# Attention of a two-layer decoder: maxima in two pairs of PSUM banks, the output side behind them, the last weight pieces in the next group

## The chip, the cores and the metric

The kernel runs on one core of one Trainium2 chip. The metric is the time of the whole program on the device in microseconds (us); lower is better.

## The reference

The input x has 4 sequences of 1024 tokens and 256 features (32 tiles of 128 rows). A context of 77 tokens stands beside each sequence. Two layers follow each other, each with a cross-attention of 16 heads of 16 features and a feed-forward part, both behind a layer norm and scaled by a gate:

```
x = x + tanh(g_xattn[0]) * cross_attention_0(layernorm(x), ctx)
x = x + tanh(g_ffn[0])   * ternary_ffn(layernorm(x))            # weights rounded to -1, 0, 1; activations to 8 bits
x = x + tanh(g_xattn[1]) * cross_attention_1(layernorm(x), ctx)
x = x + tanh(g_ffn[1])   * mixture_of_8_experts_top_2(layernorm(x))

cross_attention: q = x Wq, k = ctx Wk, v = ctx Wv; softmax(q k^T / 4) v, per head; then Wo and a bias
```

## The kernel before

The four parts run one after the other. The change lies in the attention, which runs once per layer. It works in **groups** of 512 queries (4 tiles): 8 per layer, two per sequence, named i in a layer and gi over both. All heads of a group are worked through in 10 **slots** (n = 0 to 9), each with some 8/5 heads times 77 keys on 128 partitions (slots 4 and 9 are shorter, 104 partitions).

Numbers are kept exact by splitting each operand into an upper half-precision half and a lower one. For slot n of a group there is:

- *score product* n (TensorE, lines 544 to 547), into PSUM bank 0 or 1; its last matmul subtracts the maximum of the head;
- *exponential* n (ScalarE, two passes, lines 856 and 859), once in half and once in full precision;
- *subtraction* n, full minus half: on GpSimd (line 1640) for slots 0, 1, 2, 3, 5, 7, 9, on VectorE (line 1187) for 4, 6, 8;
- *value product* n (TensorE, line 561), which waits for subtraction n and adds into banks 2 and 3.

On TensorE slot n is: score product n + 2, jobs "before", value product n, jobs "behind". The jobs belong to the groups around. For the next group: transposes of x and the *query product* (line 467 on, banks 4 and 5), then eight *maxima*: matmuls over all keys (line 493, a pair of banks each) which VectorE reduces (line 1112), their transposes (line 502) and a copy by ScalarE (line 896). For the group after the next, VectorE makes statistics and the *normalization* (four instructions of line 1095 and a cast, line 1097), and GpSimd the *lower half of x* (line 1609). For the group before, the *output side*: GpSimd makes the lower context (line 1613) and adds the bias (line 1617), TensorE transposes both halves of the context (line 449, banks 6 and 7), ScalarE copies the upper (line 900) and VectorE the lower (line 1137), TensorE makes two *projections* (line 527, banks 6 and 7), and VectorE adds them to x (line 1143). At the end of a group VectorE divides by the sums (`attend(gi, 1)`) and casts the context.

In the same slots a part of the experts' weights is split for later: each group takes one chunk in four *weight pieces*, scaled and cast by ScalarE (lines 881 and 884) and subtracted by GpSimd (line 1658); SP loads and stores the chunks.

Which slot a job stands in is written in one table, SLOTS. For TensorE place p means slot p // 2, before the value product if p is even and behind it if odd; for the other engines the number is the slot. Inside a group only one pair of banks (4 and 5, WF) is used for the maxima, so a maximum's matmuls wait for the reduction of the maximum before. In the first group of a layer, ahead of the slots, the maxima use that pair and banks 6 and 7 (WT) in turn.

Of the kernel before, what the change touches and what calls it, by code (L numbers as in the profile page):

```python
# [23 lines left out]
GT = 4  # L24
GN = GT * P
NG = NT // GT
KC = D // P
# [38 lines left out]
SLOTS = {  # L66
    "pe": {"xh": 0, "xl": 0, "q0": 1, "q1": 1, "max": (5, 6, 7, 8, 9, 10, 11, 12), "mt": 16, "ch": 10, "cl": 11, "p0": 14, "p1": 16},
    "act": {"x": 0, "q0": 2, "q1": 2, "c": 7, "mt": 9, "late": {1: ((0, 0),), 3: ((1, 0), (0, 1)), 4: ((1, 1), (0, 2)), 5: ((1, 2), (0, 3)), 6: ((1, 3),)}},
    "dve": {"x": 1, "q0": 3, "q1": 3, "max": (3, 3, 3, 4, 4, 5, 6, 7), "stats": 1, "attend": 4, "c": 6, "out": 9, "norm": 6},
    "pool": {"c": 4, "rsqrt": 4, "bias": 5, "x": 7, "late": {6: (0, 1), 8: (2, 3)}, "lo": (0, 1, 2, 3, 5, 7, 9)},  # L70
}


def build(nc, x, ctxT, g_att, g_ffn, attn_w, attn_bcol, attn_brow, fw1, fb1, fw2, fb2,
          wr, ew1, eb1, ew2, eb2, c32, c16, ind, selk, count, out):
    es = ExitStack()
    with es:
# [114 lines left out]
        LP = 4  # L192
# [215 lines left out]
        def _(pe):  # L408
# [43 lines left out]
            def query_jobs(l, i, b, par, first=False):  # L452
# [28 lines left out]
                def max_scores(n, other=False):  # L481

                    base_ = WT if other and n % 2 else WF

                    def run():
                        t, g = n // KC, n % KC
                        if n == 0:
                            pe.wait_ge(sem("qhi_ready"), KC * (gi + 1))
                            pe.wait_ge(sem("qlo_ready"), KC * (gi + 1))
                        else:  # L490
                            after(pe, "max_done", GT * KC * gi + n - (1 if other else 0))
# [12 lines left out]
                return x_hi, x_lo, q0, q1, [max_scores(n, first) for n in range(GT * KC)], max_t  # L504

            def out_jobs(l, i):
# [3 lines left out]
                def c_hi():  # L510
                    pe.wait_ge(sem("chi_ready"), gi + 1)
                    transposes(WT, cs[0]).then_inc(sem("cT_ps"), 1)
# [53 lines left out]
            def weight_sums():  # L566

                pe.wait_ge(sem("w_sums"), 1)
                T.matmul(ps[:, 7, 0:2], onef, wsm[:, 0:2], start=True, stop=True).then_inc(sem("w_tot"), 1)
# [15 lines left out]
            def slots(front, back):  # L585
# [4 lines left out]
                at = SLOTS["pe"]  # L590
# [14 lines left out]
            def batch(l, b, first=False, last=False):  # L605
                before, behind = slots(query_jobs(l, 2 * b + 1, b, 1), None if first else out_jobs(l, 2 * b - 1))
                if first and l == 0:
                    behind.setdefault(5, []).append(weight_sums)
# [4 lines left out]
            def attention(l):  # L613
# [3 lines left out]
                xh, xl, q0, q1, mxs, mt = query_jobs(l, 0, 0, 0, first=True)  # L617
# [405 lines left out]
        def _(dve):  # L1023
# [84 lines left out]
            def maxima(gi, n, other=False):  # L1108
                t, g = n // KC, n % KC
                bank = WT if other and n % 2 else WF  # L1110
# [724 lines left out]
```

## Time and profile before

| | us |
|---|---|
| median of 3 runs | 1260.23 |
| the runs | 1257.39 to 1270.21 |
| the profiled execution | 1262.43 |
| its span, first to last instruction | 1260.5 |
| busy in the span: TensorE, VectorE, ScalarE, GpSimd | 1034.8, 889.0, 579.2, 672.2 |
| mean granted TensorE clock | 0.918 |

The profile is of one execution. Its own time is 1.9 us more than its span, and 2.2 us above the median. Engines are named PE (TensorE), PEld (its weight loads), DVE (VectorE), ACT (ScalarE), POOL (GpSimd) and SP. Matmuls are pipelined: a row's duration reaches past the start of the next, so how long a job takes TensorE is read from start to start. A row "[1.14 <-POOL area L1640]" says that the engine was idle for 1.14 us and that an instruction of that line on GpSimd ended it.

### The profile page before, as it was taken

What the parts mean: (1) busy time and instruction counts of PE and PEld (TensorE: products, weight loads), DVE (VectorE), ACT (ScalarE), POOL (GpSimd) and SP (SyncE); (2) the same over time, 40 slices, a digit from 0 to 9 for tenths busy, and PEclk for the clock granted to TensorE, in tenths of its full rate; (3) what the DMA queues carried; (4) which work ended last, traced back from release to release, by engine and by line L of the source; (5) the groups of instructions that cost most, each with busy time, mean ns of one, the idle gap of its engine ahead of it and who ended that gap; (6) DMA issues with size and microseconds to landing.
All of it is one profiled execution on the core that took longest, in us unless ns stands there. A gap on an engine that the chain in (4) does not pass through costs nothing.

```text
span 1260.5 us, 28518 instructions
## 1 busy us (share of the span) xinstructions
PE 1034.8 (82%) x9367; PEld 747.9 (59%) x9428; DVE 889.0 (71%) x2037; ACT 579.2 (46%) x1083; POOL 672.2 (53%) x584
## 2 busy tenths in 40 slices
PE   5778888866878776788888753699999999999996
PEld 3344555443444443345555452588888888888885
DVE  5787887756888758778777696556666666666663
ACT  3345655636877773455666531132223332223331
POOL 5357776765656544476677710134454545454543
PEclk9779999988989887899999965599999999999998
DMA  9002112013111100012111158122323223323231
GB/s 305 1 17 72 35 35 68 18 38 116 51 51 34 51 1 34 1 35 89 64 51 52 68 181 258 60 35 40 49 42 48 47 37 50 51 44 50 41 43 18
DMA packets 55965, 74.99 MB, mean 59 GB/s; under 512 B 11154, under 2 KB 44308, under 8 KB 55764
## 3 DMA queue, kind: packets, MB, share of 16 engines
q1 hardware_dynamic: 38420, 46.13, 11.4%
q0 software_dynamic: 15168, 19.50, 9.6%
q10 hardware_dynamic: 2304, 8.39, 2.0%
q8 instruction: 46, 0.75, 0.2%
q14 instruction: 27, 0.22, 0.1%
HBM read 48.69 MB, written 27.13 MB: 60 GB/s over the span
## 4 chain that ended last, share of the span: by engine, by line
PE 50%; DVE 23%; POOL 11%; issue 6%; ACT 6%; DMA 3%; SPq 1%; POOLq 0%; another core or an unknown queue 0%; ACTq 0%; DVEq 0%
PE ps L779 17%; PE ps L793 16%; DVE WE L1112 5%; POOL area L1640 3%; POOL WE L1609 2%; PE ps L493 2%; PE ps L657 2%; DVE area L1187 2%; DVE WE L1095 2%; PE ps L561 1%; PE ps L767 1%; POOL WE L1691 1%; PE ps L544 1%; ACT WE L931 1%; ACT area L856 1%
## 5 line engine op out<-in xcount | busy, mean ns | idle before, releaser
L1002 ACT ACTIVATE X<-ps,b1t 128x256 f32<-128x256 f32 x312 | 131.0, 471 | 335.4 <-PE ps L779 335.4
L1750 POOL DMA_INDIRECT out<-area x78 | 129.8, 1665 | 206.0 <-DMA out<-area 115.1
L779 PE MATMUL ps<-area,WE 128*128 128x256 f16 x1872 | 216.4, 276 | 5.6 <-DVE area L1492 3.4
L793 PE MATMUL ps<-WE,X 128*128 x1872 | 210.6, 273 | 0.0
L779 PEld LDWEIGHTS ps<-area,WE 128*128 x1872 | 183.6, 99 | 35.1 <-issue 11.0
L793 PEld LDWEIGHTS ps<-WE,X 128*128 128x128 f16 x1872 | 181.5, 98 | 20.4
L1640 POOL TENSOR_TENSOR area<-WE,area 128x512 f16<-128x512 f32 (+1 forms) x112 | 134.7, 1204 | 88.9 <-ACT WE L859 87.1
L856 ACT ACTIVATE area<-ps 128x512 f16<-128x512 f32 (+1 forms) x160 | 96.3, 602 | 108.8 <-remote 71.2
L1742 POOL DMA_INDIRECT area<-rows,area x82 | 83.8, 1022 | 95.2 <-DVE area L1528 60.4
L1112 DVE TENSOR_REDUCE WE<-ps 128x8 bf16<-128x616 f32 x128 | 101.3, 797 | 38.7 <-PE ps L493 38.1
L561 PE MATMUL ps<-WE,area 128*128 128x51 f16 (+1 forms) x1920 | 77.4, 187 | 47.0 <-DVE area L1187 23.1
L561 PEld LDWEIGHTS ps<-WE,area 128*128 128x128 f16 (+1 forms) x1920 | 68.1, 97 | 74.7 <-DVE area L1187 32.0
L1511 DVE TENSOR_TENSOR X<-X 128x512 f16<-128x512 f32 x156 | 108.1, 693 | 5.4
L1507 DVE CAST X<-X 128x512 f16<-128x512 f32 x156 | 66.8, 428 | 50.5 <-ACT X L1002 45.2
L859 ACT ACTIVATE WE<-ps 128x512 f32<-128x512 f32 (+1 forms) x160 | 96.3, 602 | 10.3 <-DVE area L1187 9.5
L657 PE MATMUL ps<-area,WE 128*128 128x512 f32 x128 | 69.0, 666 | 33.8 <-POOL WE L1704 33.8
L493 PE MATMUL ps<-WE 128*128 128x308 f16 x256 | 60.8, 324 | 28.3 <-DVE WE L1112 24.7
L1521 DVE COPY area<-area 128x1 int32 (+1 forms) x78 | 12.0, 154 | 80.1 <-PE ps L793 72.5
L544 PE MATMUL ps<-WE 128*128 128x512 f16 (+1 forms) x160 | 64.7, 404 | 2.2 <-ACT WE L896 1.8
L545 PE MATMUL ps<-WE 128*128 128x512 f16 (+1 forms) x160 | 64.2, 402 | 0.0
L546 PE MATMUL ps<-WE 128*128 128x512 f16 (+1 forms) x160 | 63.8, 399 | 0.0
L1187 DVE TENSOR_TENSOR area<-WE,area 128x512 f16<-128x512 f32 (+1 forms) x48 | 55.5, 1155 | 6.2 <-ACT WE L859 6.1
(226 smaller groups left out, 1960.9 us busy)
## 6 DMA issues: line engine op xcount, KB each, us to landing
area<-ew SPq DMA_DIRECT2D x24, 512.0 KB, 4.0
WE<-late ACTq DMA_DIRECT2D x16, 512.0 KB, 6.7
WE<-ew SPq DMA_DIRECT2D x8, 512.0 KB, 4.5
late<-WE SPq DMA_DIRECT2D x8, 512.0 KB, 3.0
late<-area SPq DMA_DIRECT2D x8, 512.0 KB, 2.8
out<-X SPq DMA_DIRECT2D x8, 512.0 KB, 4.6
rows<-area SPq DMA_DIRECT2D x8, 512.0 KB, 4.9
X<-x SPq DMA_DIRECT2D x3, 1024.0 KB, 11.5
```

Source lines behind the costliest of these rows:

```text
L493: last = T.matmul(ps[:, base_ + h, 0:4 * NK], qT[:, par, 0, g, t * P:(t + 1) * P], KB[:, b, 0, g, h * 4 * NK:(h + 1) * 4 * NK], start=True ...
L561: last = T.matmul(o, PP[0:rows, (NSLOT * par + n) % NPB, a, t * P:(t + 1) * P], V[0:rows, b, n, w * 3 * VW:(w + 1) * 3 * VW], start=c == 0 ...
L657: T.matmul(ps[:, HB[t % 2] + h, :], diag[:, t % 2, :], fb1c[:, h * 512:(h + 1) * 512], start=True, stop=False)
L779: last = T.matmul(ps[:, H1 + q, (m % 2) * ST:(m % 2 + 1) * ST], lw, xsT[:, par, w, c, :], start=n == 0, stop=n == 5)
L793: last = T.matmul(ps[:, YB2[s_], 0:D], hid[:, par, w, m * ST + s_ * P:m * ST + (s_ + 1) * P], rw, start=n == 0, stop=n == 3 * MC - 1)
L856: A.activation(PP[0:rows, (NSLOT * par + n) % NPB, 0, :], src, ACT.Exp, scale=HD ** -0.5 / WS)
L859: A.activation(PT[0:rows, n % 2, :], src, ACT.Exp, scale=HD ** -0.5 / WS).then_inc(sem("p_ready"), 1)
L1002: last = A.activation(gel[:, q, v * ST:(v + 1) * ST], ps[:, 1 + q, v * ST:(v + 1) * ST], ACT.Gelu, bias=b1t[:, bass.ds(e * MC + 2 * q + v, ...
L1112: V_.tensor_reduce(mx[:, t, g * HG:(g + 1) * HG], ps[:, bank:bank + 2, 0:4 * NK].rearrange("p a (h k) -> p a h k", k=NK), AX.X, ALU.max, n ...
L1511: V_.tensor_tensor(hid[:, par, 1, q * 512:(q + 1) * 512], gel[:, q, :], hid[:, par, 0, q * 512:(q + 1) * 512], ALU.subtract).then_inc(sem( ...
L1640: G.tensor_tensor(PP[0:rows, buf, 1, :], PT[0:rows, n % 2, :], PP[0:rows, buf, 0, :], ALU.subtract).then_inc(sem("plo_pool"), 1)
L1750: G.indirect_dma_start(out, bass.IndirectOffsetOnAxis(ap=scatter_now[:, par, s_:s_ + 1], axis=0), yb[:, par, s_, :], None, bounds_check=B ...
```

## The change

All of it is in the attention.

- Every group's maxima use banks 4 and 5 and banks 6 and 7 in turn. A maximum's matmuls wait for the reduction of the last but one.
- Banks 6 and 7 belong to the output side as well, so this comes behind the maxima: the context's transposes wait until all maxima of the next group are reduced, and the second maximum waits for the additions to x of an earlier group. In the table the transposes go from places 10 and 11 to 13 and 15, the projections from 14 and 16 to 18 and 19. The last group of a layer has no maxima beside it and keeps the old places (`pe_last`, `c_last`).
- The maxima stand closer: places 5 to 10 on TensorE in the stead of 5 to 12, slots 3 to 5 on VectorE in the stead of 3 to 7. Their transposes go from place 16 to 13 and ScalarE's copy from slot 9 to 7.
- VectorE copies the lower context in slot 8 in the stead of 6, and adds the projections to x after the group's last division and cast.
- GpSimd's third and fourth weight pieces go from slot 8 to slot 0 of the next group; those of a layer's last group stand behind its lower context and bias.
- In the first group two jobs of the ternary weights (`means`, `rounded`) move from slots 6, 7, 8 to 8, 8, 9.

```diff
 SLOTS = {
-    "pe": {"xh": 0, "xl": 0, "q0": 1, "q1": 1, "max": (5, 6, 7, 8, 9, 10, 11, 12), "mt": 16, "ch": 10, "cl": 11, "p0": 14, "p1": 16},
-    "act": {"x": 0, "q0": 2, "q1": 2, "c": 7, "mt": 9, "late": {1: ((0, 0),), 3: ((1, 0), (0, 1)), 4: ((1, 1), (0, 2)), 5: ((1, 2), (0, 3)), 6: ((1, 3),)}},
-    "dve": {"x": 1, "q0": 3, "q1": 3, "max": (3, 3, 3, 4, 4, 5, 6, 7), "stats": 1, "attend": 4, "c": 6, "out": 9, "norm": 6},
-    "pool": {"c": 4, "rsqrt": 4, "bias": 5, "x": 7, "late": {6: (0, 1), 8: (2, 3)}, "lo": (0, 1, 2, 3, 5, 7, 9)},
+    "pe": {"xh": 0, "xl": 0, "q0": 1, "q1": 1, "max": (5, 5, 6, 7, 8, 9, 9, 10), "mt": 13, "ch": 13, "cl": 15, "p0": 18, "p1": 19},
+    "pe_last": {"ch": 10, "cl": 11, "p0": 14, "p1": 16},
+    "act": {"x": 0, "q0": 2, "q1": 2, "c": 7, "mt": 7, "late": {1: ((0, 0),), 3: ((1, 0), (0, 1)), 4: ((1, 1), (0, 2)), 5: ((1, 2), (0, 3)), 6: ((1, 3),)}},
+    "dve": {"x": 1, "q0": 3, "q1": 3, "max": (3, 3, 3, 4, 4, 5, 5, 5), "stats": 1, "attend": 4, "c": 8, "c_last": 6, "norm": 6},
+    "pool": {"c": 4, "rsqrt": 4, "bias": 5, "x": 7, "late": {0: (-2, -1), 6: (0, 1)}, "lo": (0, 1, 2, 3, 5, 7, 9)},
 }
...
-                def max_scores(n, other=False):
-
-                    base_ = WT if other and n % 2 else WF
+                def max_scores(n):
+
+                    base_ = WT if n % 2 else WF
...
+                        elif n == 1:
+                            after(pe, "att_out", 2 * (gi - 2))
                         else:
-                            after(pe, "max_done", GT * KC * gi + n - (1 if other else 0))
+                            after(pe, "max_done", GT * KC * gi + n - 1)
...
                 def c_hi():
                     pe.wait_ge(sem("chi_ready"), gi + 1)
+                    after(pe, "att_out", 2 * gi)
+                    if i + 2 < NG:
+                        pe.wait_ge(sem("max_done"), GT * KC * (gi + 3))
                     transposes(WT, cs[0]).then_inc(sem("cT_ps"), 1)
...
                 pe.wait_ge(sem("w_sums"), 1)
+                pe.wait_ge(sem("max_done"), 2 * GT * KC)
...
-                at = SLOTS["pe"]
+                at = SLOTS["pe"] if front else SLOTS["pe_last"]
...
-                return {(0, 2): [sums], (0, 3): [sums_end], (0, 6): [means], (0, 7): [lambda: rounded(0)], (0, 8): [lambda: rounded(1)],
+                return {(0, 2): [sums], (0, 3): [sums_end], (0, 8): [means, lambda: rounded(0)], (0, 9): [lambda: rounded(1)],
...
-                    if back and n == at["c"]:
+                    if back and n == (at["c"] if front else at["c_last"]):
                         ctx_lo(gi - 1)
-                    if back and n == at["out"]:
-                        add_out(l, gi - 1, i - 1, 0)
-                        add_out(l, gi - 1, i - 1, 1)
-                        if l:
-                            router_stats(gi - 1, i - 1)
...
                 attend(gi, 1)
                 ctx_hi(gi)
+                if back:
+                    add_out(l, gi - 1, i - 1, 0)
+                    add_out(l, gi - 1, i - 1, 1)
+                    if l:
+                        router_stats(gi - 1, i - 1)
...
                     for q in at["late"].get(n, ()):
-                        late_lo(gi, q)
+                        if q >= 0:
+                            late_lo(gi, q)
+                        elif back:
+                            late_lo(gi - 1, LP + q)
...
                 c_lo(NG * (l + 1) - 1)
                 add_bias(NG * (l + 1) - 1, NG - 1)
+                late_lo(NG * (l + 1) - 1, LP - 2)
+                late_lo(NG * (l + 1) - 1, LP - 1)
```

Three places show how the instructions stand. The first is TensorE at the end of a group, from slot 6 or 7 on. Before (line 527 is a projection, 561 a value product, 502 the maxima's transposes, 544 to 547 a score product):

```order
L527 MATMUL ps<-WE,area 128x256 x12
L561 MATMUL ps<-WE,area 128x51 x12
L502 MATMUL ps<-k,WE 128x128 x4
L527 MATMUL ps<-WE,area 128x256 x12
L561 MATMUL ps<-WE,area 128x51 x12
L544 MATMUL ps<-WE 128x512
L545 MATMUL ps<-WE 128x512
L546 MATMUL ps<-WE 128x512
L547 MATMUL ps<-WE,indt 128x512
L561 MATMUL ps<-WE,area 128x51 x12
```

After, with the new line numbers (533 a projection, 567 a value product, 450 transposes of the context, 550 to 553 a score product):

```order
L567 MATMUL ps<-WE,area 128x51 x12
L450 MATMUL ps<-k,area 128x128 x8
L567 MATMUL ps<-WE,area 128x51 x12
L550 MATMUL ps<-WE 128x512
L551 MATMUL ps<-WE 128x512
L552 MATMUL ps<-WE 128x512
L553 MATMUL ps<-WE,indt 128x512
L533 MATMUL ps<-WE,area 128x256 x12
L567 MATMUL ps<-WE,area 128x51 x12
L533 MATMUL ps<-WE,area 128x256 x12
```

Both projections moved from around value product 7 to around value product 9.

The second is VectorE between the query product's lower half and the end of the group. Before (1112 a maximum, 1187 subtractions 4, 6 and 8, 1122 and 1127 the first division, 1137 the lower context, 1095 and 1097 the normalization, 1143 the addition to x):

```order
L1112 TENSOR_REDUCE WE<-ps 128x8 x3
L1187 TENSOR_TENSOR area<-WE,area 104x512
L1112 TENSOR_REDUCE WE<-ps 128x8 x2
L1122 RECIPROCAL WE<-ps 128x16 x2
L1127 TENSOR_TENSOR WE<-ps,WE 128x128 x4
L1112 TENSOR_REDUCE WE<-ps 128x8
L1187 TENSOR_TENSOR area<-WE,area 128x512
L1112 TENSOR_REDUCE WE<-ps 128x8
L1137 COPY area<-ps 128x1024
L1095 TENSOR_SCALAR WE<-X,WE 128x256 x4
L1097 CAST WE<-WE 128x1024
L1112 TENSOR_REDUCE WE<-ps 128x8
```

After (1119 a maximum, 1194 a subtraction, 1129 and 1134 the division, 1102 and 1104 the normalization, 1144 the lower context):

```order
L1119 TENSOR_REDUCE WE<-ps 128x8 x3
L1194 TENSOR_TENSOR area<-WE,area 104x512
L1119 TENSOR_REDUCE WE<-ps 128x8 x2
L1129 RECIPROCAL WE<-ps 128x16 x2
L1134 TENSOR_TENSOR WE<-ps,WE 128x128 x4
L1119 TENSOR_REDUCE WE<-ps 128x8 x3
L1194 TENSOR_TENSOR area<-WE,area 128x512
L1102 TENSOR_SCALAR WE<-X,WE 128x256 x4
L1104 CAST WE<-WE 128x1024
L1194 TENSOR_TENSOR area<-WE,area 128x512
L1144 COPY area<-ps 128x1024
```

All maxima now stand ahead of subtraction 6 and the normalization, and the lower context behind subtraction 8.

The third is ScalarE from exponential 7 on. Before (856 and 859 an exponential, 900 the upper context, 896 the maxima):

```order
L856 ACTIVATE area<-ps 128x512
L859 ACTIVATE WE<-ps 128x512
L900 COPY area<-ps 128x1024
L856 ACTIVATE area<-ps 128x512
L859 ACTIVATE WE<-ps 128x512
L856 ACTIVATE area<-ps 104x512
L859 ACTIVATE WE<-ps 104x512
L896 COPY WE<-ps 128x512
```

After (863 and 866 an exponential, 907 the upper context, 903 the maxima):

```order
L863 ACTIVATE area<-ps 128x512
L866 ACTIVATE WE<-ps 128x512
L907 COPY area<-ps 128x1024
L903 COPY WE<-ps 128x512
L863 ACTIVATE area<-ps 128x512
L866 ACTIVATE WE<-ps 128x512
L863 ACTIVATE area<-ps 104x512
L866 ACTIVATE WE<-ps 104x512
```

The copy of the maxima moved from behind exponential 9 to ahead of exponential 8.

## Rows read from the trace of the kernel before

**Rows 1.** Page, costliest groups: shapes, count | busy us, mean ns | idle before, releasers.

```profile
L493 PE MATMUL ps<-WE 128*128 128x308 f16 x256 | 60.8, 324 | 28.3 <-DVE WE L1112 24.7
```

**Rows 2.** Busy time by stretch: four groups of layer 0, five of layer 1.

```profile
core 0: us, PE busy (x) PEld busy (x) DVE busy (x) ACT busy (x) POOL busy (x), PEclk, DMA share, GB/s
...
115.10:220.70 105.60, 90.46 (x977) 56.51 (x994) 81.26 (x173) 66.81 (x133) 76.86 (x64) 1.00 0.13 41
...
546.20:678.20 132.00, 113.05 (x1220) 70.62 (x1240) 108.59 (x236) 83.53 (x166) 96.07 (x80) 1.00 0.18 59
```

**Rows 3.** TensorE in order of time, one group: start, us, instructions [idle before].

```profile
167.89 0.39 PE L467 MATMUL ps<-WE 128*128 128x512 f16 x1 [0.35 <-ACT WE L888]
...
184.46 1.47 PE L527 MATMUL ps<-WE,area 128*128 128x256 f16 x12
185.77 0.47 PE L561 MATMUL ps<-WE,area 128*128 128x51 f16 x12
...
188.25 0.48 PE L561 MATMUL ps<-WE,area 128*128 128x51 f16 x12 [0.33 <-DVE area L1187]
...
190.53 0.48 PE L561 MATMUL ps<-WE,area 104*128 104x51 f16 x12 [1.14 <-POOL area L1640]
190.85 0.38 PE L544 MATMUL ps<-WE 128*128 128x512 f16 x1
...
191.71 0.38 PE L544 MATMUL ps<-WE 128*128 128x512 f16 x1
...
192.57 1.06 PE L449 MATMUL ps<-k,WE 128*128 128x128 f16 x16
...
194.29 0.39 PE L467 MATMUL ps<-WE 128*128 128x512 f16 x1 [0.35 <-ACT WE L888]
```

**Rows 4.** VectorE and GpSimd in order of time, the same group.

```profile
168.90 2.44 POOL L1640 TENSOR_TENSOR area<-WE,area 128x512 f16<-128x512 f32 x2 [3.34 <-ACT WE L859]
...
174.66 0.80 DVE L1112 TENSOR_REDUCE WE<-ps 128x8 bf16<-128x616 f32 x1 [0.53 <-PE ps L493]
...
180.68 1.80 POOL L1658 TENSOR_TENSOR WE<-WE 128x256 f16<-128x256 f32 x2
...
181.27 0.68 DVE L1187 TENSOR_TENSOR area<-WE,area 128x512 f16<-128x512 f32 x1
...
182.44 1.16 POOL L1640 TENSOR_TENSOR area<-WE,area 128x512 f16<-128x512 f32 x1
...
182.60 0.68 DVE L1137 COPY area<-ps 128x1024 f16<-128x1024 f16 x1
...
183.20 1.52 DVE L1095 TENSOR_SCALAR WE<-X,WE 128x256 f32<-128x256 f32 x4
...
184.75 0.69 DVE L1097 CAST WE<-WE 128x1024 f16<-128x1024 f32 x1
...
185.53 2.12 POOL L1609 TENSOR_TENSOR WE<-WE 128x1024 f16<-128x1024 f32 x1 [1.93 <-DVE WE L1097]
...
186.07 2.12 DVE L1187 TENSOR_TENSOR area<-WE,area 128x512 f16<-128x512 f32 x1
```

**Rows 5.** ScalarE in order of time, the same group: upper context and maxima.

```profile
180.49 1.02 ACT L900 COPY area<-ps 128x1024 f16<-128x1024 f16 x1
...
186.65 0.59 ACT L896 COPY WE<-ps 128x512 bf16<-128x512 bf16 x1 [0.90 <-PE ps L502]
```

**Rows 6.** VectorE and GpSimd in order of time, end of layer 1.

```profile
723.45 5.21 DVE L1171 TENSOR_SCALAR area<-X,area 128x256 f32<-128x256 f32 x4
723.61 2.22 POOL L1613 TENSOR_TENSOR area<-WE,area 128x1024 f16<-128x1024 f32 x1 [3.69 <-DVE area L1133]
...
725.79 2.39 POOL L1617 TENSOR_TENSOR X<-X,WE 128x1024 f32<-128x1024 f32 x1
...
731.23 1.37 DVE L1171 TENSOR_SCALAR area<-X,area 128x256 f32<-128x256 f32 x4
```

**Rows 7.** TensorE's idle in the seventh group, then the stretch behind it.

```profile
233.51 0.57 PE L561 MATMUL ps<-WE,area 104*128 104x51 f16 x12 [3.43 <-DVE area L1187]
...
233.50:237.00 3.50, 3.35 (x21) 1.69 (x22) 2.62 (x8) 1.22 (x3) 3.09 (x6) 0.53 0.00 0
```

More of the change, by code:

```diff
@@ L450, in transposes, with query_jobs @@
                 return last
-            def query_jobs(l, i, b, par, first=False):
+            def query_jobs(l, i, b, par):
                 gi = i + NG * l
@@ L503, in max_t @@
                     last.then_inc(sem("mxT_ps"), 1)
-                return x_hi, x_lo, q0, q1, [max_scores(n, first) for n in range(GT * KC)], max_t
+                return x_hi, x_lo, q0, q1, [max_scores(n) for n in range(GT * KC)], max_t
             def out_jobs(l, i):
@@ L607, in batch @@
                 if first and l == 0:
-                    behind.setdefault(5, []).append(weight_sums)
+                    behind.setdefault(7, []).append(weight_sums)
                 half(l, 2 * b, b, 0, before, behind, b)
@@ L616, in attention @@
                 pe.wait_ge(sem("vlo_ready"), B * (l + 1))
-                xh, xl, q0, q1, mxs, mt = query_jobs(l, 0, 0, 0, first=True)
+                xh, xl, q0, q1, mxs, mt = query_jobs(l, 0, 0, 0)
                 xh()
@@ L1106, in q_lo, with maxima @@
                                         ALU.add, ALU.subtract).then_inc(sem("qlo_ready"), 1)
-            def maxima(gi, n, other=False):
+            def maxima(gi, n):
                 t, g = n // KC, n % KC
-                bank = WT if other and n % 2 else WF
+                bank = WT if n % 2 else WF
                 dve.wait_ge(sem("max_ps"), GT * KC * gi + n + 1)
@@ L1316, in attention @@
                 for n in range(KC * GT):
-                    maxima(NG * l, n, other=True)
+                    maxima(NG * l, n)
                 if l == 0:
```

## The prediction

> **What bounds the kernel now.** I read the page's costliest groups first. TensorE idles 28.3 us in front of the matmuls of the maxima, 24.7 us of it for VectorE's reduction [rows 1]. That is a sum over the program and does not say what ends last, so I went to the busy table by stretch: four groups of layer 0 take 105.6 us and five of layer 1 take 132.0 us, 26.4 us each, at full TensorE clock [rows 2]. In these nine groups every job of the plan is present; the others lack the output side or the normalization, or carry extra work. One of the nine, from query product (167.89) to query product (194.29), stands for all [rows 3].
>
> Its end, read backwards: the query product follows the score products of slots 1 and 2 of the next group, transposes and a copy (190.85 to 194.29); ahead of them value product 9, which waited 1.14 us for GpSimd, and value product 8 at 188.25, which waited for VectorE's subtraction 8 [rows 3]. That subtraction is written down with 2.12 us, subtraction 6 with 0.68 [rows 4]. It ends at 188.19, 0.54 us after GpSimd's lower half of x (185.53 + 2.12 = 187.65): it stood behind that instruction and then ran. The lower half began when the normalization (183.20) and its cast were done. So the second half of a group hangs on this chain: normalization, GpSimd's lower half, subtraction 8, value product 8. The maxima stand ahead of it, and the 0.53 us that VectorE idles for a maximum's matmul count only as far as they delay the normalization.
>
> That VectorE and GpSimd exclude each other is seen best where the router's rows are normalized: four such instructions take 5.21 us beside two GpSimd instructions of 2.22 and 2.39 us, and 1.37 us alone [rows 6]. They take turns: a VectorE instruction waits out a whole GpSimd one, then the next GpSimd instruction goes ahead of VectorE's next.
>
> **The change part by part**, for one of the nine groups, against the profiled execution (1262.43 us, span 1260.5; 2.2 us above the median of the three runs, 1260.23).
>
> *Maxima in two pairs.* VectorE loses three idles of 0.53 us (one of them in [rows 4]), 1.6 us. The copy of the lower context (0.60 us, from 182.60 to 183.20) goes behind subtraction 8, and the eighth maximum, some 0.8 us, goes ahead of the normalization. So VectorE would reach the normalization at 183.20 - 1.6 - 0.6 + 0.8 = 181.8. Most of that is not worth anything: from 180.68 to 183.60 GpSimd is in its two weight pieces and subtraction 7 [rows 4]. Taking turns, the first two of the four normalizations each wait for one of these and each push the next, so that subtraction 7 ends at 183.7 to 184.1; the last two (0.3 each) and the cast (0.7) follow, and GpSimd's lower half starts between 185.2 and 185.7, against 185.53 now. I take no gain. The bounds are 1.7 us gained, if the normalization met no GpSimd instruction (then 1.4 and 0.7 us after 181.8), and 0.2 lost.
>
> *ScalarE.* The upper copy of the context (1.02 us) and that of the maxima (0.59) [rows 5] now stand behind exponential 7 and wait for transposes that come after value product 6. Exponential 8 stands behind both. Counted from subtraction 6 (over at 182.0 to 182.4): value product 0.3, twelve transposes 0.9 (sixteen take 1.06 [rows 3]), two copies 1.5, exponential 1.1, so subtraction 8 may start at about 185.9. It is hidden by GpSimd's lower half, which holds the port until 187.4 or later; without that cover it would set the end itself.
>
> *The output side behind.* A projection takes TensorE 1.31 us (184.46 to 185.77) [rows 3]. Both projections ran until now while TensorE had to wait for subtraction 8 anyway. Now they stand behind it. From value product 8 on, the old row is 6.04 us (188.25 to 194.29). The new one is value product 0.32, score product 0.86, projection 1.31, value product 0.32, projection 1.31, and the 3.44 us from 190.85 to 194.29: 7.56 us. The 1.14 us wait at value product 9 is already gone in it: subtraction 9 follows subtraction 8 on GpSimd and is over at about 189.4, the first projection at 190.7. So **+1.5 us** a group, bounds 0 (if the whole chain ahead came 1.5 us earlier) and 1.7.
>
> *Weight pieces.* The last two (some 1.3 us together) left the place ahead of subtraction 9, which is the vanished 1.14 us, and stand behind the next subtraction 0, where GpSimd idles 3.34 us for the next exponential [rows 4]. SP's store and load of the pieces issue some 2 us later and have a whole group to land. With that cover gone it would cost up to 1.3 us.
>
> *TensorE's clock.* Without the projections TensorE has value product 7 (at 184.1), eight transposes (half of 1.06) and nothing more until 188.2: an idle of 3.3 to 3.6 us where until now the longest was 1.14. After an idle of 3.43 us, up to 233.51, the granted clock was 0.53 from 233.5 to 237 [rows 7], nearly all of it the level of 1.2 GHz. Such a stretch costs half its length, 1.7 us, since TensorE is what the end of the group consists of. I expect it in two groups of three: **+1.1 us** on average, bounds 0 and 1.7.
>
> *Other groups.* The first group of each layer has no output side; it keeps the gains, 1.6 us of idles and 1.14 us, **-2.7 us** each, bounds -4 and 0. Its ternary jobs only change places behind subtraction 8, where VectorE waits. In the second group of layer 0 and the last two of each layer I see gain and longer tail cancel: 0, bounds -1.5 and +1.5 (the last groups keep TensorE's old places). At the end of layer 1 VectorE's router rows wait for all weight pieces, which now stand behind the lower context and the bias on GpSimd; VectorE's own four normalizations last until 728.66 there [rows 6], which hides all but **+0.5 us**, bound +2.
>
> *Sum:* 9 x (1.5 + 1.1) = 23.4, minus 5.4, plus 0.5: +18.5 us. That is 1280.9 for such an execution, and 1278.7 on the median; I say **1279 us**, slower.
>
> **Rivals.**
> 1. *Subtraction 8 goes first.* If exponential 8 is done before the normalization's cast, VectorE takes the port ahead of GpSimd's lower half, and subtraction 8 ends some 2.0 us earlier. For it: 185.9 against 185.2 to 185.7 is close. Against it: the estimate puts it behind each time. TensorE then idles little, keeps its clock, and waits about 0.8 us at value product 9: 26.4 - 2.0 + 1.5 + 0.8 = 26.7. Nine times 0.3, minus 4.9: 1258 us. The Trainium skill ("SBUF — State Buffer", Who interferes with whom) says that issue order decides who blocks on the port that VectorE and GpSimd share; by that, this rival is decided by the order of the two starts alone, and no row here shows the reversed order.
> 2. *Idle without a lower clock.* The steady groups' idles of up to 1.14 us left the clock at 1.00 [rows 2]; if those of 3.3 us are broken up by the transposes or come out shorter, only the tail is left: 9 x 1.5 - 4.9 = +8.6, 1269 us.
> 3. *The maxima set the pace (faster).* If the normalization finds GpSimd idle and subtraction 8 goes first, all that VectorE saves moves the chain, and the projections run in TensorE's remaining waits. The most this can give back is the 24.7 us of rows 1: 1235 us. For it: the largest named wait of the attention is this one. Against it: the longest waits of the steady group's end name subtractions. The Trainium skill ("Perfetto Trace Analysis", Matmuls) advises independent matmul groups to rotate through different banks, so that emptying one overlaps the next group's matmuls; by that rule the time would be this rival's. The rows agree that a matmul waits for its reduction now, but not that this ends last.
> 4. *Worse:* every group loses the clock and the first groups gain nothing: 9 x 3.2 + 2 = +31, 1291 us.
>
> **How the numbers follow.** Forecast 0.45, rival 1 0.20, rival 2 0.18, rival 3 0.12, rival 4 0.05. One per cent (12.6 us) is about what a measurement of this kernel tells from no change. Slower by more: the forecast without its lower edge (0.41), rival 4, and the upper edge of rival 2 (0.03): 0.49. Faster by more: rival 3 and a little of rival 1: 0.14. Within: 0.37. The range reaches down to rival 1 with 1.1 us of the maxima's bound in each of the nine groups (1248) and up to rival 4 (1291); it leaves out rival 3 and some 0.08 besides.
>
> **What would show it.** Query product to query product in the nine groups: 28 to 29.5 us (rival 1: 26.7; rival 3: below 25). Value product 8 waiting 3 us and more for subtraction 8, this one still with 2 us beside GpSimd's lower half. The normalization with more than 2.5 us, against 1.52. No wait of the maxima's matmuls for more than 0.5 us. Granted clock below 1 inside the nine groups. Value product 9 without a wait. The forecast is wrong if subtraction 8 is a short one, or if the idle ahead of it is below 2 us.

## The result, and the profile after

The changed kernel takes **1287.31 us** in the median of 4 runs (1280.91 to 1288.37), the kernel before 1263.84, now of 4 runs (1257.39 to 1270.21): ratio **1.0166**, interval 1.0107 to 1.0225. It is slower, as forecast; whether by more than 2 per cent the interval leaves open. The profiled execution took 1280.91 us, 18.5 more than the profiled one of before; the sum in the prediction was 18.5.

The first view is again the page's costliest groups; a row ends with the idle time ahead of the group and what ended most of it. Before, the value products stood there so:

```profile
L561 PE MATMUL ps<-WE,area 128*128 128x51 f16 (+1 forms) x1920 | 77.4, 187 | 47.0 <-DVE area L1187 23.1
```

After, the value products (L567) and the maxima (L496):

```profile
L567 PE MATMUL ps<-WE,area 128*128 128x51 f16 (+1 forms) x1920 | 78.0, 188 | 65.8 <-DVE area L1194 62.4
...
L496 PE MATMUL ps<-WE 128*128 128x308 f16 x256 | 58.2, 323 | 22.2 <-DVE WE L1119 20.0
```

The maxima lost 6.1 us of their 28.3 [rows 1]. The value products, which the change does not name, gained 18.8. Their waits for VectorE's subtractions rose by 39.3, from 23.1 to 62.4, while those for GpSimd's, such as the 1.14 us at value product 9 [rows 3], fell from 17.6 to 1.4.

By stretch, the four steady groups of layer 0 and the five of layer 1 (columns as in [rows 2]):

```profile
112.90:228.20 115.30, 92.69 (x992) 58.01 (x992) 89.08 (x173) 65.16 (x133) 78.54 (x64) 0.97 0.12 37
553.30:699.40 146.10, 117.16 (x1241) 72.24 (x1242) 116.88 (x235) 81.53 (x166) 98.20 (x80) 0.96 0.17 56
```

105.6 and 132.0 us [rows 2] became 115.3 and 146.1, and the granted clock is below 1. From query product to query product the nine take 28.02 or 28.03 us (four of them), 29.64 to 29.69 (three), 30.17 and 30.19 (two, both in layer 1). One of 29.64 us, TensorE in order of time, to be read beside [rows 3]:

```profile
185.06 0.49 PE L567 MATMUL ps<-WE,area 128*128 128x51 f16 x12 [0.90 <-DVE area L1194]
...
187.23 0.61 PE L450 MATMUL ps<-k,area 128*128 128x128 f16 x8
191.03 0.48 PE L567 MATMUL ps<-WE,area 128*128 128x51 f16 x12 [3.19 <-DVE area L1194]
...
192.35 2.77 PE L533 MATMUL ps<-WE,area 128*128 128x256 f16 x12
194.91 0.71 PE L567 MATMUL ps<-WE,area 104*128 104x51 f16 x12
195.46 1.47 PE L533 MATMUL ps<-WE,area 128*128 128x256 f16 x12
...
200.21 0.39 PE L468 MATMUL ps<-WE 128*128 128x512 f16 x1 [0.35 <-ACT WE L895]
...
220.67 0.48 PE L567 MATMUL ps<-WE,area 128*128 128x51 f16 x12 [3.19 <-DVE area L1194]
...
221.85 1.47 PE L533 MATMUL ps<-WE,area 128*128 128x256 f16 x12
```

Value product 8 waits 3.19 us for subtraction 8. Behind the same idle a projection takes 2.77 us in this group and 1.47 in the next (221.85): in the first the clock had fallen. From 191.0 to 195.5 the mean granted clock is 0.62, between the levels of 1.2 and 2.4 GHz:

```profile
191.00:195.50 4.50, 4.47 (x41) 3.12 (x42) 0.57 (x1) 1.08 (x2) 2.73 (x4) 0.62 0.00 0
```

VectorE, the same group, to be read beside [rows 4]: subtraction 6, normalization, cast, subtraction 8, lower context.

```profile
183.83 1.18 DVE L1194 TENSOR_TENSOR area<-WE,area 128x512 f16<-128x512 f32 x1
184.93 2.57 DVE L1102 TENSOR_SCALAR WE<-X,WE 128x256 f32<-128x256 f32 x4
187.53 0.69 DVE L1104 CAST WE<-WE 128x1024 f16<-128x1024 f32 x1
188.78 2.19 DVE L1194 TENSOR_TENSOR area<-WE,area 128x512 f16<-128x512 f32 x1 [0.56 <-ACT WE L866]
190.89 0.68 DVE L1144 COPY area<-ps 128x1024 f16<-128x1024 f16 x1
```

GpSimd: two weight pieces, subtraction 7, lower half of x, subtraction 9.

```profile
183.79 1.74 POOL L1668 TENSOR_TENSOR WE<-WE 128x256 f16<-128x256 f32 x2
185.50 1.20 POOL L1647 TENSOR_TENSOR area<-WE,area 128x512 f16<-128x512 f32 x1
188.30 2.12 POOL L1616 TENSOR_TENSOR WE<-WE 128x1024 f16<-128x1024 f32 x1 [1.60 <-DVE WE L1104]
190.38 1.61 POOL L1647 TENSOR_TENSOR area<-WE,area 104x512 f16<-104x512 f32 x1
```

The chain is the old one. The normalization starts 14.36 us after the query product of its group (170.57), 0.95 earlier than before (15.31), and needs 2.57 us beside the pieces and subtraction 7 instead of 1.52. So the lower half of x starts at 17.73 against 17.64, and subtraction 8 is over at 20.40 against 20.30. VectorE came to subtraction 8 0.48 us after GpSimd had begun.

### The profile page after: what moved, and what is told of

Same layout as the page of the kernel before. It is cut to its first block, busy times and chain, and to the rows that moved or that the text cites. A ratio compares the mean times of both kernels' runs of the same rounds, so it can differ in the third digit from the quotient of the medians.

```text
span 1278.6 us, 28593 instructions
## 1 busy us (share of the span) xinstructions
PE 1044.9 (82%) x9427; PEld 752.9 (59%) x9428; DVE 903.8 (71%) x2037; ACT 573.9 (45%) x1083; POOL 670.6 (52%) x584
## 4 chain that ended last, share of the span: by engine, by line
PE 49%; DVE 15%; ACT 5%; POOL 4%; issue 4%; DMA 3%; SPq 0%; POOLq 0%; ACTq 0%; DVEq 0%
PE ps L786 17%; PE ps L800 15%; DVE WE L1119 3%; DVE area L1194 2%; PE ps L664 2%; PE ps L533 2%; PE ps L567 1%; PE ps L774 1%; POOL WE L1703 1%; ACT WE L938 1%; ACT WE L935 1%; PE ps L669 1%; DMA rows<-area 1%; DVE WE L1134 1%; PE ps L550 1%
## 5 line engine op out<-in xcount | busy, mean ns | idle before, releaser
L1647 POOL TENSOR_TENSOR area<-WE,area 128x512 f16<-128x512 f32 (+1 forms) x112 | 138.3, 1236 | 119.3 <-ACT WE L866 117.5
L567 PE MATMUL ps<-WE,area 128*128 128x51 f16 (+1 forms) x1920 | 78.0, 188 | 65.8 <-DVE area L1194 62.4
L567 PEld LDWEIGHTS ps<-WE,area 128*128 128x128 f16 (+1 forms) x1920 | 70.3, 98 | 97.9 <-DVE area L1194 78.5
L1119 DVE TENSOR_REDUCE WE<-ps 128x8 bf16<-128x616 f32 x128 | 95.0, 790 | 16.2 <-PE ps L496 15.5
L1194 DVE TENSOR_TENSOR area<-WE,area 128x512 f16<-128x512 f32 (+1 forms) x48 | 64.8, 1351 | 17.6 <-ACT WE L866 17.6
L496 PE MATMUL ps<-WE 128*128 128x308 f16 x256 | 58.2, 323 | 22.2 <-DVE WE L1119 20.0
```

The costliest lines, as they stand in the source:

```text
L567: last = T.matmul(o, PP[0:rows, (NSLOT * par + n) % NPB, a, t * P:(t + 1) * P], V[0:rows, b, n, w * 3 * VW:(w + 1) * 3 * VW], start=c == 0 ...
L1119: V_.tensor_reduce(mx[:, t, g * HG:(g + 1) * HG], ps[:, bank:bank + 2, 0:4 * NK].rearrange("p a (h k) -> p a h k", k=NK), AX.X, ALU.max, n ...
L1194: V_.tensor_tensor(PP[0:rows, buf, 1, :], PT[0:rows, n % 2, :], PP[0:rows, buf, 0, :], ALU.subtract).then_inc(sem("plo_dve"), 1)
L1647: G.tensor_tensor(PP[0:rows, buf, 1, :], PT[0:rows, n % 2, :], PP[0:rows, buf, 0, :], ALU.subtract).then_inc(sem("plo_pool"), 1)
```

## The experiments

In all of them I read the distance of query products in the nine steady groups first. Time and ratio to the kernel before contain more: from the span's start to the second query product 53 us pass in some profiles (before, after, e4, e5) and 56 to 58 in the others, whatever the edit. Each ratio is to executions of the kernel before taken beside that run, so it does not follow from the medians of this table alone.

| run | median us | ratio, interval | layer 0, us a group | layer 1 |
|---|---|---|---|---|
| changed kernel | 1287.31 | 1.0166, 1.0107 to 1.0225 | 28.02 to 29.69 | 28.03 to 30.19 |
| e1, projections ahead | 1272.27 | 1.0084, 1.0044 to 1.0124 | 27.08 | 26.71 to 28.52 |
| e2, lower half of x last | 1263.35 | 1.0002, 0.9964 to 1.0041 | 26.52 | 26.88 to 27.32 |
| e3, idle filled | 1272.09 | 1.0086, 1.0044 to 1.0128 | 28.02 | 28.02 to 28.52 |
| e4, pieces alone | 1248.36 | 0.9889, 0.9796 to 0.9983 | 25.47 | 25.47 |
| e5, pieces back | 1290.24 | 1.0250, 1.0170 to 1.0331 | 28.03 to 29.69 | 29.63 to 30.73 |
| e6, e4 and lower half of x last | 1269.61 | 1.0054, 1.0012 to 1.0095 | 26.87 | 26.87 to 27.35 |
| e7, e1 and additions later | 1259.75 | 1.0005, 0.9964 to 1.0045 | 26.71 | 26.55 to 26.72 |
| e8, reordered | 1267.12 | 1.0044, 1.0014 to 1.0075 | 27.05 | 27.05 |
| e9, e8 and bias in slot 5 | 1251.91 | 0.9921, 0.9887 to 0.9955 | 25.39 | 25.39 |
| e10, tail alone | 1295.85 | 1.0279, 1.0187 to 1.0371 | 27.90 to 30.62 | 27.90 to 29.59 |
| e11, e9 and both transposes early | 1247.07 | 0.9870, 0.9840 to 0.9901 | 25.20 | 25.20 |
| e12, e4 again | 1253.75 | 0.9923, 0.9895 to 0.9951 | 25.47 | 25.47 |

The theory is the forecast's: the chain to subtraction 8 stays, the projections lengthen the tail behind it, and the idle ahead of it costs clock. Its rival: the loss comes from sharing the banks between maxima and output side.

**e1.** Against the changed kernel:

```diff
-"ch": 13, "cl": 15, "p0": 18, "p1": 19}
+"ch": 13, "cl": 15, "p0": 16, "p1": 18}
-"c": 8, "c_last": 6, "norm": 6
+"c": 7, "c_last": 6, "norm": 6
```

> The changed kernel with the lower context copied in slot 7 and the projections at places 16 and 18, so that the first stands ahead of value product 8. Theory (projections in the tail, and the clock that falls in the idle ahead of value product 8): subtraction 8 ends where it did, one projection of 1.31 us leaves the tail, and the idle is broken up. Query product to query product 26.7 us in all nine groups instead of 28.0 or 29.7, granted clock 1.00 there, about 9 x (1.3 + 0.9) = 20 us less: 1261 us where the changed kernel's profile has 1281. Rival (what was lost is lost in the waits of the output side for the maxima's banks): these waits stay, 1275 to 1281 us.

The idle is broken up, as TensorE shows in order of time:

```profile
188.70 1.47 PE L533 MATMUL ps<-WE,area 128*128 128x256 f16 x12 [1.13 <-DVE area L1144]
190.76 0.48 PE L567 MATMUL ps<-WE,area 128*128 128x51 f16 x12 [0.59 <-DVE area L1194]
```

The clock is 1.00 in all nine groups, and the banks are as in the changed kernel: the rival falls. But 1272.27 us is 11 above the expected 1261: 26.7 was reached in one group only; 27.08 in layer 0 and 28.5 in layer 1 are 0.4 and 1.8 too many. The cause stands on VectorE, here in layer 1 (L1150 adds the projections to x, L1157 takes the router's statistics, L1108 copies the lower half of x for the query product):

```profile
631.52 1.40 DVE L1150 SCALAR_TENSOR_TENSOR X<-ps,gsc,X 128x512 f32<-128x512 f32 x2
632.95 1.41 DVE L1157 BATCH_NORM_STATS2 area<-X 128x6 f32<-128x256 f32 x4
634.27 0.67 DVE L1108 COPY WE<-ps 128x1024 f16<-128x1024 f16 x1
```

The change put the first two ahead of the third, and the grouped lines show TensorE waiting for it in the middle of the query product, 9.1 us over the program:

```profile
L473 PE MATMUL ps<-WE 128*128 128x512 f16 x32 | 13.2, 414 | 9.1 <-DVE WE L1108 9.1
```

**e7** takes this out: e1, and the additions and statistics in slot 1 of the next group.

```diff
+if i > 1 and n == at["out"]:
+    add_out(l, gi - 2, i - 2, 0)
+    add_out(l, gi - 2, i - 2, 1)
+    if l:
+        router_stats(gi - 2, i - 2)
...
 ctx_hi(gi)
-if back:
+if i == NG - 1:
```

> The run with the projections ahead, and the additions to x with the router's statistics moved from the end of a group to slot 1 of the next group, behind VectorE's copy of the lower half of x. Theory (in that run the additions, and in layer 1 the statistics too, stand ahead of this copy, and the query product waits for it): 27.1 us a group in layer 0 become 26.7, 28.5 in layer 1 become 26.7 to 27.2, about 9 us less than that run: 1263 us. Rival (VectorE is only filled elsewhere: the lower half of the query product and the maxima come as much later): 1270 to 1273 us.

26.71 and 26.55 us a group, 1259.75 us in the median: the loss in time is gone with the changed maxima in place. It is made up in part by the weight pieces: against e4 below, which has their move alone, some 1.2 us a group are still missing, which fits the one projection (1.31 us) that still stands behind value product 8. The wait is gone too:

```profile
L473 PE MATMUL ps<-WE 128*128 128x512 f16 x32 | 13.1, 411 | 0.0
```

**e2.** The change with one number different: `"x": 7` becomes `"x": 9` in GpSimd's row.

> The changed kernel with GpSimd's lower half of x behind subtraction 9 instead of behind subtraction 7; nothing else moves. Theory (subtraction 8 stands behind the lower half of x at the port that VectorE and GpSimd share): subtraction 8 starts when exponential 8 ends and takes 0.7 us instead of 2.2, value product 8 runs 1.4 to 1.5 us earlier, the idle ahead of it falls below 2 us and the clock stays: 26.5 to 26.6 us a group, about 1259 us. Rival (the subtraction is long by itself or by its operands, or ScalarE's exponential 8 sets the place): value product 8 stays within 0.5 us of its place, 1276 to 1281 us.

VectorE and TensorE, subtraction 8 and value product 8:

```profile
190.60 0.69 DVE L1194 TENSOR_TENSOR area<-WE,area 128x512 f16<-128x512 f32 x1 [0.56 <-ACT WE L866]
```

```profile
191.35 0.48 PE L567 MATMUL ps<-WE,area 128*128 128x51 f16 x12 [1.69 <-DVE area L1194]
```

Subtraction 8 takes 0.69 us in the stead of 2.19, the idle 1.69 in the stead of 3.19, the clock stays at 1.00, and layer 0 needs 26.52 us a group: as expected to the tenth. The median is 4 us above the expected 1259: layer 1 pays up to 0.8 us a group, for the cause found in e1, and the second group of layer 0 takes 33.84 us against 31.28 in the changed kernel. The Trainium skill ("SBUF — State Buffer", Who interferes with whom) says that the order of issue decides who blocks on the pair of ports that VectorE and GpSimd share. This run agrees, 0.69 against 2.19 us for the same instruction; e6, below, does not: there subtraction 8 began before GpSimd's lower half of x and yet waited for it.

**e3.** Twelve matmuls more in the idle, whose result nobody reads; nothing of the computation is left out.

```diff
+def fill():
+    for _ in range(12):
+        T.matmul(ps[:, WF + 1, :], WQ[:, 0, 0, 0:P], xT[:, 0, 0, :], start=True, stop=True)
...
+if front and back:
+    put(15, fill)
```

> The changed kernel with twelve matmuls of 512 columns, whose result nobody reads, between the context's transposes behind value product 7 and value product 8: 2.6 us of work in the idle of 3.2 us. Theory (a part of the loss is the clock that falls in that idle): the groups of 29.7 and 30.2 us become 28.0 us, granted clock 1.00 in all nine, 5 x 1.8 = 9 us less: 1272 us. The tail stays. Rival (the long groups have another cause, or the matmuls get in the way): 1281 us or more.

```profile
116.40:228.50 112.10, 99.18 (x1029) 60.80 (x1041) 90.16 (x173) 65.16 (x133) 78.54 (x64) 1.00 0.12 39
553.55:695.60 142.05, 124.66 (x1285) 75.64 (x1300) 117.70 (x233) 81.42 (x166) 98.20 (x80) 1.00 0.17 57
```

With more work for TensorE the nine groups take 254.15 us against 261.4, at a clock of 1.00; the median is 1272.09, as expected. What is left in layer 1 over layer 0, 0.5 us in four groups, is the statistics of e1. In the changed kernel it shows in two, so the clock's part in the profiles is these 7 us and 1 more.

**e10.** The other way round: the kernel before, with late projections and late additions alone.

```diff
-"mt": 16, "ch": 10, "cl": 11, "p0": 14, "p1": 16}
+"mt": 16, "ch": 10, "cl": 11, "p0": 18, "p1": 19}
...
 pe.wait_ge(sem("chi_ready"), gi + 1)
+after(pe, "att_out", 2 * gi)
```

> The kernel before with one part of the change alone: both projections at places 18 and 19 in the stead of 14 and 16, and the additions to x behind the last division; the maxima keep their one pair of banks, the context's transposes wait for the additions of the group before, all else stays. Theory (projections in the tail, and the idle that they leave ahead of value product 8): 26.4 us a group become 27.9 us at full clock, and 29.5 us where the clock falls, 1276 to 1286 us, as much as the whole change lost. Rival (the loss comes from the maxima's banks or from the order of the copies on ScalarE and VectorE): within 5 us of the kernel before.

27.90 us at full clock and 29.5 to 29.6 with the clock fallen, as expected; one group took 30.62. The median, 1295.85, is 10 us above the expected range. The maxima still used one pair of banks here. So late projections and additions alone cost as much as the change, if not more. The idle ahead of value product 8 came in two parts here, 1.28 us ahead of the maxima's four transposes and 1.65 us behind them, and the clock still fell in five of the nine groups; in e2 one idle of 1.69 us left it at 1.00.

**e4** moves only the weight pieces, in the kernel before; **e5** undoes only that in the changed kernel.

```diff
-"late": {6: (0, 1), 8: (2, 3)}
+"late": {0: (-2, -1), 6: (0, 1)}
```

> The kernel before with one part of the change alone: GpSimd's last two weight pieces in slot 0 of the next group. Theory (the 1.14 us wait of value product 9 for subtraction 9 is the pieces' doing): the wait goes, 25.3 us a group instead of 26.4, some 11 groups: 1250 us where the kernel before has 1262. Rival (the wait is only passed on, to the copies or exponentials that follow, or the pieces delay subtraction 1 of the next group): within 3 us of the kernel before.

> The changed kernel with one part undone: GpSimd's last two weight pieces again in slot 8 of their own group, ahead of subtraction 9. Theory (with a projection between value products 8 and 9, subtraction 9 has time): subtraction 9 ends 1.3 to 1.7 us later, and value product 9, which stands behind the first projection, waits for it 0.3 us at most: within 4 us of the changed kernel, 1280 to 1287 us. Rival (the pieces are worth in the changed kernel what they were worth alone, 1 us a group): about 10 to 12 us slower than the changed kernel, 1292 us or more.

In e4 value product 9 follows without a wait (1.14 us in [rows 3]); value product 8 now follows the second projection:

```profile
160.52 0.48 PE L561 MATMUL ps<-WE,area 128*128 128x51 f16 x12 [0.34 <-DVE area L1187]
...
161.70 0.47 PE L561 MATMUL ps<-WE,area 104*128 104x51 f16 x12
```

25.47 us a group: this part of the change is a gain by itself. In e5 the pieces stand ahead of subtraction 9 again (194.44 to 196.19), and value product 9 (197.58) has no wait either, since the first projection stands ahead of it:

```profile
197.58 0.48 PE L567 MATMUL ps<-WE,area 104*128 104x51 f16 x12
```

The one group at full clock takes 28.03 us, as in the changed kernel, so there the pieces are worth nothing. The other three of layer 0, 29.28 to 29.69, and all of layer 1 lost the clock (0.90 over those five). The median came out 3 us above both the changed kernel and the expected range and 2 below the rival's; by the times alone e5 is not settled.

**e6.** e4 with `"x": 9` as in e2.

> The kernel before with the weight pieces moved (as in the run of that part alone) and GpSimd's lower half of x behind subtraction 9. Theory: subtraction 8 becomes short and ends 1.5 us earlier, but the second projection stands ahead of value product 8 there and ends only 0.35 us before value product 8 starts now, so no more than that is gained: 25.1 us a group instead of 25.47, 1243 to 1246 us. Rival (what subtraction 8 gains is gained, as in the changed kernel): 24.0 us a group, 1233 us.

Both missed: 26.87 us, 1.4 more than e4. GpSimd and VectorE, first subtraction 9 and the lower half of x, then subtraction 8:

```profile
168.35 1.16 POOL L1640 TENSOR_TENSOR area<-WE,area 104x512 f16<-104x512 f32 x1 [2.22 <-ACT WE L859]
169.46 2.12 POOL L1609 TENSOR_TENSOR WE<-WE 128x1024 f16<-128x1024 f32 x1
```

```profile
168.61 3.53 DVE L1187 TENSOR_TENSOR area<-WE,area 128x512 f16<-128x512 f32 x1
```

VectorE came 0.26 us after subtraction 9 had begun, and waited for two GpSimd instructions instead of one. Value product 8 came 1.4 us later for it and the group is 1.4 us longer: with one pair of banks, too, subtraction 8 sets the group's end. That leaving the lower half of x for later frees subtraction 8 holds only where VectorE comes first, as in e2.

**e8, e9, e11.** A version that keeps the two pairs of banks and orders the rest by what the runs showed. Against the changed kernel, e11 (e8 has `"cl": 15` and `"bias": 8`, e9 `"cl": 15`; the additions as in e7):

```diff
-"max": (5, 5, 6, 7, 8, 9, 9, 10), "mt": 13, "ch": 13, "cl": 15, "p0": 18, "p1": 19}
+"max": (5, 5, 6, 7, 8, 9, 9, 10), "mt": 13, "ch": 13, "cl": 13, "p0": 16, "p1": 18}
-"c": 7, "mt": 7
+"c": 7, "mt": 8
-"max": (3, 3, 3, 4, 4, 5, 5, 5), "stats": 1, "attend": 4, "c": 8, "c_last": 6, "norm": 6}
+"out": 1, "max": (3, 3, 3, 4, 4, 5, 5, 6), "stats": 6, "attend": 4, "c": 7, "c_last": 6, "norm": 8}
-"rsqrt": 4, "bias": 5, "x": 7
+"rsqrt": 7, "bias": 5, "x": 9
```

> The changed kernel put in another order, from what the runs so far show: projections ahead of value products 8 and 9, lower context in slot 7, normalization behind subtraction 8 and its statistics in slot 6, GpSimd's lower half of x behind subtraction 9 and its bias in slot 8, additions to x in slot 1 of the next group, eighth maximum behind subtraction 6, ScalarE's copy of the maxima behind exponential 8. Theory (the chain normalization, lower half of x, subtraction 8 and the tail were the loss; the maxima in two pairs are worth something once these are gone): the eighth maximum stays 4 us earlier than before, value product 8 runs about 2 us earlier than in the changed kernel, 24.5 to 25 us a group, 1235 to 1242 us. Rival (the maxima in two pairs are worth nothing): no better than the kernel before with the pieces moved, 1248 us or more.

> The reordered kernel of the run before with one thing moved: GpSimd's addition of the bias back from slot 8 to slot 5. There it began 0.03 us ahead of subtraction 8, which then took 2.87 us; normalization, lower half of x and the next subtraction 0 came late behind it, and value product 0 waited 1.0 us. Theory (the order of the starts at the shared port, nothing else, made that run slow, and the maxima in two pairs are worth something): subtraction 8 takes 0.7 us, value product 8 runs 1.4 us earlier, value product 0 waits no more, 24.7 us a group instead of 27.05, 1240 to 1246 us. Rival (the maxima in two pairs bring nothing, another collision takes the place of this one): 25.5 us a group or more, 1250 us or more.

> The reordered kernel with the bias in slot 5, and one thing more: both transposes of the context at place 13, so that VectorE's copy of the lower context need not wait for value product 7. Theory (in the run before, TensorE idled 0.88 us ahead of the first projection for this copy, and this wait had taken the place of the one at value product 8): the first projection starts 1.0 us earlier and value product 8 with it; GpSimd's lower half of x and subtraction 0 give back up to 0.6 us at value product 0. 24.4 to 25.0 us a group instead of 25.39, 1243 to 1249 us. Rival (the copy is not what the projection ends up waiting for, or value product 0 gives all of it back): 25.4 us a group, 1252 us.

e8 missed by 2 us a group. GpSimd's bias began 0.03 us ahead of subtraction 8:

```profile
192.76 2.35 POOL L1629 TENSOR_TENSOR X<-X,WE 128x1024 f32<-128x1024 f32 x1
```

```profile
192.79 2.87 DVE L1194 TENSOR_TENSOR area<-WE,area 128x512 f16<-128x512 f32 x1
```

With the bias in slot 5 subtraction 8 takes 0.68 us, and value product 8 follows the first projection; this one waits 0.88 us for the lower context's copy instead:

```profile
187.63 1.47 PE L533 MATMUL ps<-WE,area 128*128 128x256 f16 x12 [0.88 <-DVE area L1144]
188.94 0.47 PE L567 MATMUL ps<-WE,area 128*128 128x51 f16 x12
```

So the collision was the cause of 1.66 us a group. But 25.39 us is 0.7 above the expected 24.7, and the time, 1251.91 us, lies in the rival's range. e11 takes the copy's wait away; value product 8 stands 18.20 us behind the query product in the stead of 19.16, and value product 0 gives most of it back to GpSimd's subtraction 0:

```profile
186.43 1.47 PE L533 MATMUL ps<-WE,area 128*128 128x256 f16 x12
...
194.42 0.47 PE L567 MATMUL ps<-WE,area 128*128 128x51 f16 x12 [1.03 <-POOL area L1652]
```

25.20 us a group lies midway between theory and rival; the time, 1247.07 us, fell into the expected range, helped by what lies outside the nine groups.

**e12** is e4 once more, beside e11 on one chip.

> The kernel before with the weight pieces moved, once more and beside the reordered kernel on the same chip, to see which of the two is faster. Theory: 25.47 us a group as in its first run, 1245 to 1251 us, 1.1 per cent below the kernel before. Rival (its first run was a lucky one): within 0.5 per cent of the kernel before.

25.47 us again, 0.8 per cent below the kernel before; the median, 1253.75, is 3 us above the expected range, and the profile lost 3 us ahead of the second query product, 3 in the second group and 7 between the layers. e11 beats both kernels, 1.3 per cent below the one before (0.9840 to 0.9901). It lies below e12 too, though 0.27 us in nine groups are only 2.4 us of those 6.7; where the rest comes from is not shown.

## Why the prediction was right, and where it was not

- *What bounds the kernel*: right. The chain normalization, lower half of x, subtraction 8 set the group's end before and after; e2 took the middle of it away and got 1.5 us a group and the clock back.
- *No gain from the maxima*: right in the end of the chain (17.73 against 17.64). One detail was wrong: I looked for no wait of the maxima over 0.5 us. TensorE waits 0.60 once a group and 20.0 us in all for VectorE; a wait of 0.59 stood in each of the nine groups before, and I had overlooked it. Subtraction 6, 1.18 us beside the pieces, cost 0.5 that I had not counted.
- *ScalarE*: right. VectorE waited 0.56 us for exponential 8 and came 0.48 us after the lower half of x had begun; by that much, inside the 0.2 to 0.7 us of the forecast, rival 1 was missed.
- *Output side*: right. From value product 8 to the query product 7.55 us (220.67 to 228.22), the sum said 7.56. With 0.10 from the later start this is 1.62 us a group (28.02 against 26.40). e1 and e10 show it both ways.
- *Weight pieces*: right that the wait at value product 9 goes. It goes for either of two reasons, the pieces' move (e4) and the projection ahead of it (e5). So the sum hid that the move alone is worth 0.9 us a group.
- *Clock*: right in kind; five of nine groups lost it, six were forecast, about 1.65 us each. e3 shows it. Why these five is not shown: which groups lose it differs from run to run (eight of nine in e5).
- *A step that was missing*: the additions and the router's statistics stand ahead of VectorE's copy of the lower half of x. In the changed kernel this cost 0.5 us in two groups of layer 1; once the tail is short, 1.8 (e1, e7). I had moved the additions and looked only at who waits for them, not at what stands behind them.
- *Other groups*: mis-sized, and the errors cancel. First groups -3.8 and -2.6 us (forecast -2.7 each); second group of layer 0 +1.6 (0); its last two with the feed-forward part +2.1 (0); last two groups and router of layer 1 -1.1 (+0.5). There VectorE's four router instructions met the bias and two weight pieces of 0.7 us each on GpSimd, no longer the lower context and the bias: 3.65 us instead of 5.21 [rows 6]:

```profile
745.11 3.65 DVE L1178 TENSOR_SCALAR area<-X,area 128x256 f32<-128x256 f32 x4
```

What follows to the end of the program took 2.0 us less. The nine groups gave +23.9 (forecast +23.4): 14.6 for the output side, 8.3 for the clock and 1.0 for the step that was missing. All together are 18.1 in the span.
- *Rivals*: rival 2 (no lower clock, 1269) is what e3 made, 1272. Rival 1 (subtraction 8 first, 1258) is what e2 made, 1263. Rival 3 leans on the Trainium skill ("Perfetto Trace Analysis", Matmuls), which wants independent matmul groups to rotate through banks. Here the measurement decides: with one pair and the pieces moved 25.47 us a group (e4), with two pairs and the jobs reordered 25.20 (e11). The order differs between these two, and no run has the two pairs alone, so the banks' own share is not shown. The 24.7 us were never to be had in the nine groups: TensorE's idle ahead of the maxima was 1.43 us in each of them before, and it is still 1.10 in the changed kernel.
- *The time*: that the profiled execution agrees with the sum to 0.1 us is luck. Errors cancel in it, and it was the fastest of the four runs: the median lies 8 us above the 1279 forecast. The other three took 1287.2 to 1288.4 us at a mean granted clock of 0.906 to 0.912, the profiled one 0.909; two further executions on record took 1278.11 (0.922) and 1286.61 (0.905). No trace of these five is kept, and where the 6 to 7.5 us more lie stays open. Four more groups with the lower clock would be 6.6 us, by an estimate from the 1.65 us above; that it is so is not shown.

## What to carry to other kernels

A wait that is removed pays only if nothing behind it waits for the same engine: before moving work to make room for it, follow the chain to the end of the period and ask which step ends last now. Work that fills an engine's idle ahead of a late operand is free there and costs its full length behind it, and the idle left may cost clock as well. Of a step that moves, count what now stands behind it on its own engine, and test each part of a bundle alone: here one part was worth 1 per cent and the rest took back more.

## What the runs showed of the hardware

VectorE's subtraction, with both operands in SBUF, waits for a GpSimd instruction that it meets to end, and ends 0.55 us after it. In the nine groups of e4 it then went ahead of GpSimd's next. GpSimd's lower half of x and subtraction 9 there:

```profile
183.26 2.13 POOL L1609 TENSOR_TENSOR WE<-WE 128x1024 f16<-128x1024 f32 x1 [1.92 <-DVE WE L1097]
185.35 1.61 POOL L1640 TENSOR_TENSOR area<-WE,area 104x512 f16<-104x512 f32 x1
```

Subtraction 8 took 2.13 us from 183.81, so it ended 0.55 us after the lower half of x, and subtraction 9 took 1.61 us instead of 1.16 (e6). In e6 the same two stood the other way round, subtraction 9 first, and VectorE got no turn in between (3.52 to 3.54 us, in all nine groups), although subtraction 8 had begun 0.85 us before the lower half of x. What decides this is not settled: subtraction 9 covers 104 partitions and the other GpSimd instructions 128, but no run separates that from the order. Being short does not decide it alone: behind a weight piece of 0.67 us, in the changed kernel, subtraction 6 got its turn (1.18 us).

Not every VectorE instruction waits so. In the changed kernel the copy of the lower context out of PSUM (190.89, above) ran inside subtraction 9 on GpSimd (190.38 to 191.99) and took 0.68 us, as it did at 750.74 us with GpSimd idle.
